# Projecting x instead of the attended values, and a first quad of plain products, in a transformer block with a role adapter

## The diff under test

The probabilities now multiply v = x by the value-output product (`project_v`, `output`), so every projection takes x as its input. The first cW1 quad of each pair is four sums of two plain block products (`plain`) where it was seven products on forms, and its second layer runs before the last two of them. PSUM banks are dealt out anew: queries and v use X, scores use Y. The halves of x for the next pair are made during stage m, passed through DRAM (`pass_x`) and loaded as halves (`load_x_halves`) once the forms that lie in their place have been read. Further: one split of the second-layer weights, two sums in the first quad of stage m, the gather of the sort, and the loads and splits of the adapter's bias rows and up weights stand elsewhere. The diff is cut to GpSimd's loads, VectorE's moved lines and TensorE's order; ScalarE and VectorE follow the same order.

```diff
+            def load_x_halves(t):
+                pool.dma_start(f32(xs[t % 2][:]), x_dram[t].rearrange("h p c n -> p h c n")).then_inc(x_in[t % 2], 16)
+            def pass_x(b):
+                s, r = divmod(b, 2 * DC)
+                t, c = 2 * (s + 1) + r // DC, r % DC
+                if b:
+                    pool.wait_ge(pre_stored, 32 * b)
+                pool.dma_start(pre_x[:], xT[t, :, c, :]).then_inc(pre_in, 16)
+                pool.wait_ge(pre_lo_s, b + 1)
+                pool.dma_start(x_dram[t, 0, :, c, :], f32(pre_hi[:])).then_inc(pre_stored, 16)
+                pool.dma_start(x_dram[t, 1, :, c, :], pre_x[:]).then_inc(pre_stored, 16)
...
             for s in range(NS):
-                for m in range(2, 2 * NP):
-                    load_xk(2 * NP * s + m)
-                    if s and m == 7:
-                        pool.wait_ge(z2_ready, DC * s)
-                        store_z(2 * s - 1, h1_tile, z2_stored)
-                pool.wait_ge(form_lo, 2 * NF * (s + 1))
+                last = (2 * NQ - 1) * (s + 1)
+                if s:
+                    pool.wait_ge(z2_ready, DC * s)
+                    store_z(2 * s - 1, h1_tile, z2_stored)
+                pool.wait_ge(form_lo, forms_before(2 * s + 2))
                 pool.dma_start(f2[:], xT[2 * s + 1]).then_inc(x2_in, 16)
-                pool.wait_ge(prod[P3], 2 * NQ * (s + 1))
                 if s + 1 < NS:
-                    load_x(2 * s + 2)
+                    for b in range(2 * DC):
+                        pass_x(2 * DC * s + b)
+                    pool.wait_ge(pre_stored, 32 * 2 * DC * (s + 1))
                 for c in range(DC):
                     pool.wait_ge(c1_stored[c], 16 * (s + 1))
                     pool.wait_ge(c2_stored[c], 16 * (s + 1))
+                pool.wait_ge(prod[P2], last)
                 pool.dma_start(zr[:], xT[2 * s]).then_inc(zr_in, 16)
                 pool.dma_start(zc[:], cf_dram[2 * s]).then_inc(zc_in, 16)
                 if s + 1 < NS:
-                    load_xk(2 * NP * (s + 1))
-                    load_xk(2 * NP * (s + 1) + 1)
-                    load_x(2 * s + 3)
+                    load_x_halves(2 * s + 2)
+                    pool.wait_ge(prod[P4], last)
+                    pool.wait_ge(zr_in, 16 * (s + 1))
+                    pool.wait_ge(zc_in, 16 * (s + 1))
+                    load_x_halves(2 * s + 3)
+                else:
+                    pool.wait_ge(prod[P3], last)
+                    pool.dma_start(rows_f[:, 0:KD], bd).then_inc(rows_loaded, 16)
+                    nc.gpsimd.memset(f32(brow[:]), 0.0).then_inc(brow_zero, 1)
...
             def quad(Q):
+                if q == NQ - 1:
+                    split_w2(Q, 0)
                 if q:
                     for i in range(3):
                         part(Q - 1, i)
             def tail(Q):
                 part(Q - 1, 3)
-                for j in range(2):
-                    split_w2(Q, j)
+                split_w2(Q, 1)
                 hidden_lo(Q, C22)
...
             def stage_c(s):
+                difference(s, 13)
+                split_q(Q + 1, P3)
+                sum_p6(Q + 1)
+                sum_p7(Q + 1)
+                form(s, 12)
+                form(s, 13)
...
-            def attended1(s, j, ks=range(DC)):
...
-            def attended2(s, j):
...
+            def query(s, i):
+                pe.wait_ge(w1_lo_s, ring_a(s, i % DC) + 1)
+                if s == 0 and i < 2:
+                    pe.wait_ge(wa_out, DC)
+                elif i < 2:
+                    pe.wait_ge(z1_s, DC * (s - 1) + i + 1)
+                else:
+                    pe.wait_ge(t_lo_s, 2 * DC * s + i - 1)
+                pe.wait_ge(*((x_in[i // DC], 16 * s) if s else (x_lo_s, DC * (i // DC + 1))))
+                for k in range(DC):
+                    ins = mm3(X[i % 2][:], ring(ring_a(s, i % DC), k), halves(xs[i // DC], k), k == 0, k == DC - 1)
+                ins.then_inc(proj_mm, 1)
+            def project_v(m):
+                s, p = divmod(m, 2 * NP)
+                pe.wait_ge(w1_lo_s, ring_a(s, 2 * DC - 1) + 1)
+                pe.wait_ge(*((t_lo_s, 2 * DC * s + 2 * DC - 1 + p) if p < 2 else (v_lo_s, m - 1)))
+                for k in range(DC):
+                    slot = ring_a(s, DC + k) % RING
+                    ins = mm3(X[m % 2][:], halves(xs[p // NP], k, slice(p % NP * P, (p % NP + 1) * P)),
+                              (w1_hi[:, slot, :], w1_lo[:, slot, :]), k == 0, k == DC - 1)
+                ins.then_inc(proj_mm, 1)
...
-            def values(m):
+            def output(m):
+                s, p = divmod(m, 2 * NP)
                 pe.wait_ge(pt_lo_s, m + 1)
-                pe.wait_ge(xk_lo_s, m + 1)
+                pe.wait_ge(v_lo_s, m + 1)
+                if m == 0:
+                    pe.wait_ge(sort_v, 8 + 2 * NG + 1 + (NG - 1) + 5)
+                elif p == 0:
+                    pe.wait_ge(z1_s, DC * s)
                 for h in range(2):
-                    if 2 * (m % (2 * NP)) + h >= 3:
-                        pe.wait_ge(y_lo_s, m * 2 + h - 2)
-                    wide = y_parts(v_bank(m, h))
+                    if p:
+                        pe.wait_ge(o_sum, 2 * m + h - 1)
+                    wide = o_parts(o_bank(h))
                     for c in range(2):
                         cols = slice((2 * h + c) * P, (2 * h + c + 1) * P)
-                        nc.tensor.matmul(wide[:, c], xk_hi[:, cols], pt_hl[:], start=True, stop=False)
-                        ins = nc.tensor.matmul(wide[:, c, 1], xk_lo[:, cols], pt_hl[:, 0], start=False, stop=True)
-                    ins.then_inc(y_mm, 1)
+                        nc.tensor.matmul(wide[:, c], v_hl[:, m % 2, 0, cols], pt_hl[:], start=True, stop=False)
+                        ins = nc.tensor.matmul(wide[:, c, 1], v_hl[:, m % 2, 1, cols], pt_hl[:, 0], start=False, stop=True)
+                    ins.then_inc(o_mm, 1)
+            def plain(s, which):
+                a = 2 if which in (C21, C22) else 0
+                t = which in (C22, C12)
+                pe.wait_ge(w1_lo_s, ring_p(s, a + 1) + 1)
+                pe.wait_ge(o_lo, 2 * NP * s + NP * (1 + t))
+                if which == C22:
+                    pe.wait_ge(v_lo_s, 2 * NP * (s + 1) - 1)
+                elif which == C12:
+                    pe.wait_ge(v_lo_s, 2 * NP * (s + 1))
+                elif s:
+                    pe.wait_ge(part_s, 8 * NQ * s)
+                else:
+                    pe.wait_ge(wa_out, 2 * DC)
+                bank = PLAIN[which]
+                for i in range(2):
+                    for h in range(2):
+                        x = a_form[:, ((B12, RHS[0][P3]) if t else (RHS[0][P1], RHS[0][P2]))[i][h]]
+                        ins = mm3(bank[:], ring(ring_p(s, a + i), h), (x[:, 0, :], x[:, 1, :]),
+                                  i == 0 and h == 0, i == 1 and h == 1)
+                ins.then_inc(plain_s, 1)
             def attention(s):
...
+                m0, Q = 2 * NP * s, 2 * NQ * s
                 for c in range(DC):
                     query(s, c)
+                query(s, DC)
                 scores(m0)
...
+                query(s, DC + 1)
                 scores(m0 + 1)
...
+                if s == 0:
+                    sort_gather()
+                query(s, DC + 2)
+                query(s, DC + 3)
+                project_v(m0)
+                for p in range(2 * NP - 1):
                     m = m0 + p
                     turn_p(m)
...
+                    project_v(m + 1)
+                    output(m)
                     if p + 2 < 2 * NP:
                         scores(m + 2)
...
+                m = m0 + 2 * NP - 1
+                plain(s, C11)
+                turn_p(m)
+                plain(s, C21)
+                output(m)
+                second1(Q)
+                plain(s, C22)
+                plain(s, C12)
...
+                seen = ((gelu_s, 4 * old + C11 + 1), (sum_s, sums + 5), (sum_s, sums + 4), (sum_s, sums + 1))
+                if g % 2 == 0:
+                    out_ = (o_sum, 4 * NP * (g // 2 + 1))
+                    seen = ((gelu_s, 4 * old + C22 + 1), out_, out_, (gelu_s, 4 * old + C12 + 1))
+                for k, first_seen in zip((P1, P5, P7, P6), seen):
                     pe.wait_ge(w1_lo_s, ring_q(Q, k) + 1)
                     if q == 1:
-                        pe.wait_ge(*seen)
+                        pe.wait_ge(*first_seen)
                     else:
                         pe.wait_ge(part_s, 4 * (Q - 2) + BANK[k] + 1)
+                    if q == 1 and g % 2 == 0 and k != P1:
+                        pe.wait_ge(form_lo, forms_before(g) + DIFF_A.index((k, 1)) + 1)
                     product(Q, k, js)
-                second1(old)
+                if q > 1 or g % 2:
+                    second1(old)
                 add_products(Q, js)
...
-            def first_quad_c(s):
...
```

(287 more changed lines are left out.)

642 lines of the change are left out of this document (274 added, 368 removed).

## The computation

```
q, k, v = x @ Wq, x @ Wk, x @ Wv
attn = softmax(einsum('btd,bTd->btT', q, k) * D ** -0.5)
a = einsum('btT,bTd->btd', attn, v) @ Wp + bp
c = gelu(a @ cW1 + cb1) @ cW2 + cb2 + onehot(target)
m = gelu(concat([a, c]) @ mW1 + mb1) @ mW2 + mb2
z = clip(x + c + m, 0, 1)
h = gelu(z @ W_down[role] + b_down[role])
y = z + h @ W_up[role] + b_up[role]
out = layernorm(y) * gamma[role] + beta[role]
```

## Baseline

| | |
|---|---|
| three runs | 2145.2, 2146.16, 2148.73 us |
| profiled execution | 2150.73 us, span 2149.1 us |
| TensorE matmul busy | 2040.3 us, 95% |
| TensorE weight load busy | 1681.7 us, 78% |
| VectorE busy | 1437.4 us, 67% |
| ScalarE busy | 968.3 us, 45% |
| GpSimd busy | 76.7 us, 4% |
| chain that ended last | TensorE 84%, VectorE 9%, ScalarE 4% |
| DMA | 171.08 MB, 80 GB/s mean |

### Profiler output for the unedited kernel

The page is one execution under the profiler, slowest core; times in us unless marked ns, Lnnn a source line. Parts: engine busy times, 40 slices in busy tenths (PEclk is TensorE's granted clock), DMA queues, the critical chain, the costliest instruction groups (busy, mean ns, idle before and its releaser), DMA issues.

```text
span 2149.1 us, 28677 instructions
## 1 busy us (share of the span) xinstructions
PE 2040.3 (95%) x9372; PEld 1681.7 (78%) x9373; DVE 1437.4 (67%) x2701; ACT 968.3 (45%) x1953; POOL 76.7 (4%) x144
## 2 busy tenths in 40 slices
PE   7899999999899999999899999999899999999797
PEld 6778878887778878887678878887678878887676
DVE  6777676555776676556776776556776785554887
ACT  4654443333554443333554453333654453333564
POOL 0000000000000000000000000000000000000122
PEclk9999999999999999999999999999999999999999
DMA  4111131113211132114211231114211222112544
GB/s 168 50 50 59 57 111 59 59 53 134 88 50 58 51 118 59 57 32 157 89 50 44 65 118 59 34 55 157 89 40 50 69 96 64 47 59 104 186 126 114
DMA packets 107966, 171.08 MB, mean 80 GB/s; under 512 B 11645, under 2 KB 71552, under 8 KB 104256
## 3 DMA queue, kind: packets, MB, share of 16 engines
q1 hardware_dynamic: 98672, 126.19, 18.6%
q0 software_dynamic: 9168, 43.26, 6.0%
HBM read 141.62 MB, written 27.79 MB: 79 GB/s over the span
## 4 chain that ended last, share of the span: by engine, by line
PE 84%; DVE 9%; ACT 4%; issue 1%; DMA 1%; SPq 0%; DVEq 0%; POOL 0%; ACTq 0%; POOLq 0%
PE y L1526 17%; PE y L1528 17%; PE y L1527 17%; PE x L1526 10%; PE x L1528 10%; PE x L1527 10%; ACT p_exp L718 1%; DVE s_sb L1199 1%; DVE w_lo L1005 1%; DVE a_forms L1148 1%; PE x L1856 1%; DVE f L1143 1%; DVE t_hi_lo L1238 1%; DMA h_tile<-wp 1%; DVE y_hi_lo L1227 0%
## 5 line engine op out<-in xcount | busy, mean ns | idle before, releaser
L614 ACT CAST w_hi<-w_blocks 128x512 fp32r<-128x512 f32 (+1 forms) x476 | 236.5, 515 | 138.7 <-PE y L1528 85.3
L1005 DVE TENSOR_TENSOR w_lo<-w_blocks,w_hi 128x512 fp32r<-128x512 f32 (+1 forms) x476 | 254.7, 559 | 66.3 <-ACT w_hi L614 66.3
L1526 PE MATMUL x<-h_hi,w_hi 128*128 128x512 f32 x512 | 199.6, 390 | 5.9 <-DVE w_lo L1041 5.9
L1526 PE MATMUL y<-h_hi,w_hi 128*128 128x512 f32 x512 | 199.5, 390 | 5.9 <-DVE w_lo L1041 5.9
L1528 PE MATMUL x<-h_hi,w_lo 128*128 128x512 f32 x512 | 199.3, 389 | 0.0
L1528 PE MATMUL y<-h_hi,w_lo 128*128 128x512 f32 x512 | 199.3, 389 | 0.0
L1527 PE MATMUL x<-h_lo,w_hi 128*128 128x512 f32 x512 | 199.2, 389 | 0.0
L1527 PE MATMUL y<-h_lo,w_hi 128*128 128x512 f32 x512 | 199.2, 389 | 0.0
L1526 PE MATMUL x<-a_forms,w_hi 128*128 128x512 f32 x448 | 178.2, 398 | 18.5 <-ACT f L672 8.3
L1526 PE MATMUL y<-a_forms,w_hi 128*128 128x512 f32 x448 | 174.7, 390 | 6.7 <-DVE f L1099 6.7
L1084 DVE TENSOR_TENSOR h_lo<-f,h_hi 128x512 fp32r<-128x512 f32 x256 | 171.3, 686 | 12.3 <-ACT f L672 11.9
(11 more groups left out here) (239 smaller groups left out, 4230.9 us busy)
## 6 DMA issues: line engine op xcount, KB each, us to landing
w_blocks<-w1m SPq DMA_DIRECT2D x128, 256.0 KB, 3.4
w_blocks<-w1c SPq DMA_DIRECT2D x64, 256.0 KB, 3.2
w_st<-w2c SPq DMA_DIRECT2D x64, 256.0 KB, 3.2
w_st<-w2m SPq DMA_DIRECT2D x64, 256.0 KB, 3.9
zs<-z_by_batch SPq DMA_DIRECT2D x68, 128.0 KB, 2.1
xk_st<-xk POOLq DMA_DIRECT2D x32, 256.0 KB, 3.0
cms<-f SPq DMA_DIRECT2D x32, 256.0 KB, 2.8
z_cms<-cms POOLq DMA_DIRECT2D x8, 1024.0 KB, 6.5
```

The costliest lines, as they stand in the source:

```text
L614: nc.scalar.copy(w1_hi[:, w % RING, cols], src).then_inc(w1_hi_s, 1)
L1005: nc.vector.tensor_tensor(w1_lo[:, w % RING, cols], src, f32(w1_hi[:, w % RING, cols]), ALU.subtract).then_inc(w1_lo_s, 1)
L1526: nc.tensor.matmul(ps, w[0], x[0], start=first, stop=False, skip_group_check=more)
```

## Measured

Faster: a run takes 3.4% less time than it did.

The kernel after takes 2074.93 us (four runs, 2071.05 to 2075.56) against 2145.99 us (four runs, 2145.2 to 2148.73): ratio 0.9663, 95% interval [0.9646, 0.968], 71.1 us less. The profiled executions took 2150.73 and 2075.36 us, with spans of 2149.1 and 2073.8 us: 75.3 us apart.

What follows compares the result with a forecast made beforehand. The prediction took TensorE to bound the kernel and summed 2146 - 48 (waits gone) + 5 (added matmuls) + 9 (waits for halves) = 2112 us, set at 2110 us for fewer drained pipelines, range 2082 to 2142 us.

Steps and rivals of the forecast that it cites:

- TensorE bounds the kernel: Whole kernel: a steady quad has no idle time, 112 matmuls in 25 us; time is lost in waits at stage joins.
- 48 us go of the 62.7 us: TensorE's waits around attention, first modifier quad and last second layers: 48 of 62.7 us go, the rest stays around plain products.
- The covering of the last block's forms by a second layer: First cW1 quad: a second layer covers the differences, part of the 48 us of waits expected to go.
- six matmuls more per pair cost 5.4 us: First cW1 quad: plain products need 6 more matmuls for each of four pairs of tiles, 5.4 us added.
- the 2 MB loads of x's halves bring back 9 us of waits: Three joins: halves load behind two 1 MB loads, 20 to 27 us against 21.4 us of matmuls; say 9 us in all.
- the adapter's start is level: Start of the adapter: taken as level, with no term in the sum.
- 2 us for drained pipelines: TensorE's stalls: fewer of them spare drained pipelines, a little less time, 2110 us instead of the summed 2112 us.
- The feared way to a slower time: Halves 10 us late three times, ScalarE's queue holding TensorE 12 us more in four pairs: 2188 us; chance of slower 0.13.

## Looking back

### Why the prediction had the right sign and half the size

The main cause of the 71 us is that TensorE no longer waits inside attention and the first quad, because work that needs only x now stands where it had to wait. The four attention stretches are 49 of the 75 us between the two profiled spans: attention of the third pair takes 58.4 us where it took 73.3 us, with the same 192 projection matmuls and no idle time. With the probabilities' product put ahead of the projection of x in TensorE's order, nothing else changed, the kernel took 2175.4 us, 100 us more: TensorE idled 65.5 us ahead of these products instead of 1.4 us.

Point by point:

- *That TensorE bounds the kernel and that idle time at stage joins is what can be saved:* right. Of the 75.3 us between the two profiled spans, 55.6 us are idle time of TensorE (108.8 to 53.2 us).
- *That 48 us go of the 62.7 us that TensorE waits ahead of the value products, the products on attention's forms, the first modifier quad and each stage's last second layer:* right, 49.0 us went (13.7 us left). One of a stage's two splits of second-layer weights, moved from the stage's end into its last quad, is in that with 5.9 us twice; with that split put back alone the kernel took 11.0 us more. The covering of the last block's forms by a second layer was named too; with that layer put behind the plain products of the second tile the kernel took 20.1 us more.
- *That six matmuls more per pair cost 5.4 us:* the 24 are in the count (9396 against 9372), and 24 matmuls take 5.44 us in a steady stretch of the kernel after; no run tried the price alone.
- *That the 2 MB loads of x's halves bring back 9 us of waits:* wrong. The step that failed is the adding up of loads as if one followed another at 5 to 7 us per MB, 20 to 27 us for two loads of 1 MB and one of 2 MB. They run together, 416 GB/s in a window of the third pair; there the halves landed 14.0 us after the first of the three was issued, and at the three joins they landed 7.0 to 8.4 us before the first query started. The Trainium skill (DMA: Bandwidth & Descriptors, Two DMAs through the same engine are not ordered) says that within one queue of a DMA engine descriptors start in order but are pipelined; the trace agrees, with the three loads of the third pair issued on one queue within 1.1 us and landed 5.2, 8.4 and 13.0 us after their issue.
- *That the adapter's start is level, and that no other wait moves:* wrong by about 7 us (55.6 - 49.0). The scores' wait of 6.6 us went, the sort's 3.4 us went, the adapter's first wait fell from 8.1 to 4.9 us; part of that is made up by other small waits and by the ends of the span.
- *That a saved wait is worth its idle time and 2 us for drained pipelines:* wrong, and the largest miss: the sum had no term for the clock. TensorE's busy time fell by 19.7 us although it has 5.4 us more to do, so 25.1 us came off the matmuls themselves. 15.3 us are the granted clock (2149.1 x 0.011 - 2073.8 x 0.004), which in the kernel before went from 2.4 to 1.2 GHz after the waits of attention and of the first quad, and at the start and at the adapter; by the means of all runs it is 12 us (2146 x 0.010 - 2075 x 0.0045). Both are upper bounds, as part of the half-clock time lies in waits. Some 8 us are pipelines that no longer drain. This is an estimate: 47 waits of more than 0.15 us fewer (50 against 97) at 0.389 - 0.227 = 0.16 us, the modelled length of a matmul less the spacing of starts.

The sum on the profiled spans: 55.6 + 15.3 + 9.8 - 5.4 = 75.3 us, where 9.8 us is what is left of the busy time and the 8 us of drains are most of it; that the sum closes is no proof of its last two terms. Against the forecast gain of 36 us that is 39 us more: 9 us for loads that did not hold anything up, about 7 us of small waits, 15 us of clock, and the 8 us by which the remaining 9.8 us exceed the 2 us that were forecast.

That the clock really costs time, and does not merely fall inside waits, is shown by filling: eight useless matmuls in each uncovered wait of the exchanged order took 28 us off its 2175.4 us with no wait for data shorter, the granted clock of one pair's blocks going from 0.79 to 1.00. In the kernel before, useless matmuls in four waits of a pair took 4.3 us off. What part of the clock's 12 to 15 us belongs to which of the change's steps was not separated.

The feared way to a slower time, late halves and a longer ScalarE queue after the last block, did not come about: what remains there is 5.2 us ahead of products and 3.1 + 1.9 us ahead of second layers, over all four pairs.

### What to carry to other kernels

When a step's chain goes through other engines, look for a product that can be rewritten to need only data that was there all along (here probabilities by (x by a weight product) instead of (probabilities by x) by the weight product); the arithmetic is the same, but it can now stand in the wait. When you price a saved wait on TensorE, add to the idle time the drained pipeline, about 0.16 us a wait here, and look at the granted clock of the stretches behind clusters of waits. When you price loads, look at what the DMA engines move in the busiest stretch, and not at the time of one load times their number.

### What was not expected of the hardware

The clock went to 1.2 GHz behind waits of at most 2.1 us each: in the kernel before it fell behind one wait of 1.40 and one of 0.39 us (at 1025.2 us) and behind waits of 0.90, 1.66 and 2.07 us (at 1100.2 us), for about 3.4 us each time, while the kernel after, with waits of 0.49, 1.30 and 0.69 us in the same quad, kept 1.00. Matmuls that nobody reads, put into waits that they about filled, took 28 us off one kernel and 4.3 us off another.
